# Edge weights of a graph attention kernel: one-hots weighted from PSUM, log 2 added to the score, the copy on ScalarE

**Profile.** How to read it: one execution, slowest core, us unless ns; L and a number is a source line. 1 busy time by engine, 2 the same in 40 slices (tenths; PEclk the granted TensorE clock), 3 DMA queues, 4 the chain that set the end, 5 groups by cost and what they waited for, 6 DMA issues and landing times.

```text
span 2281.2 us, 25865 instructions
## 1 busy us (share of the span) xinstructions
PE 1511.8 (66%) x8562; PEld 1424.1 (62%) x8562; DVE 848.2 (37%) x2607; ACT 354.3 (16%) x1049; POOL 1301.5 (57%) x1349
## 2 busy tenths in 40 slices
PE   6246666666768338888888878815666566666666
PEld 5236556656667237788888878714665555666666
DVE  3423333333334203333333333412444444444455
ACT  1001111111111001111111111200222222222223
POOL 3766666666661466666666666076555556666630
PEclk9995655555555557777777677955777778788778
DMA  3412222222221233333333333133333333333320
GB/s 95 128 47 59 63 65 58 62 59 61 59 63 32 77 92 96 100 105 105 106 101 104 102 101 101 33 104 90 95 96 88 93 93 96 100 97 97 101 60 6
DMA packets 113600, 187.65 MB, mean 82 GB/s; under 512 B 25977, under 2 KB 76336, under 8 KB 113448
## 3 DMA queue, kind: packets, MB, share of 16 engines
q0 software_dynamic: 56752, 148.07, 24.6%
q1 hardware_dynamic: 55624, 35.86, 5.2%
q10 hardware_dynamic: 1082, 1.99, 0.2%
HBM read 175.39 MB, written 10.86 MB: 82 GB/s over the span
## 4 chain that ended last, share of the span: by engine, by line
PE 42%; another core or an unknown queue 19%; issue 17%; DVE 13%; DVEq 3%; DMA 2%; ACT 2%; SPq 1%; ACTq 0%
PE ps L1884 20%; PE ps L1902 5%; PE ps L1872 3%; PE ps L1906 2%; DVEq L2266 2%; PE ps L1840 2%; PE ps L1863 2%; DVE mem L2213 2%; PE ps L1831 1%; DMA mem<-dloc_d 1%; PE ps L1927 1%; PE ps L1848 1%; DVE mem L2209 1%; DVE mem L2186 1%
## 5 line engine op out<-in xcount | busy, mean ns | idle before, releaser
L1608 POOL DMA_INDIRECT mem<-feats,mem x1320 | 1287.4, 975 | 876.4 <-issue 337.5
L1884 PE MATMUL ps<-mem 128*128 128x128 f32 x4400 | 847.4, 356 | 8.3 <-issue 7.5
L1884 PEld LDWEIGHTS ps<-mem 128*128 128x128 f32 x4400 | 770.5, 262 | 17.2 <-issue 10.2
L1698 ACT ACTIVATE mem<-ps 128x80 f32 (+5 forms) x660 | 202.7, 307 | 1210.3 <-PE ps L1884 593.5
L1848 PE MATMUL ps<-mem 128*72 128x48 f32 (+2 forms) x150 | 33.7, 317 | 314.0 <-DVE mem L2126 259.6
L1902 PE MATMUL ps<-mem 128*128 128x64 f32 (+3 forms) x1200 | 211.1, 339 | 42.3 <-issue 36.4
L1902 PEld LDWEIGHTS ps<-mem 128*128 128x128 f32 (+1 forms) x1200 | 201.7, 253 | 50.1 <-issue 49.7
L1848 PEld LDWEIGHTS ps<-mem 128*72 128x72 f32 (+2 forms) x150 | 22.8, 203 | 331.0 <-DVE mem L2126 272.0
L1872 PE MATMUL ps<-mem 126*128 126x4 f32 (+1 forms) x444 | 87.2, 314 | 163.5 <-issue 119.6
L1872 PEld LDWEIGHTS ps<-mem 126*128 126x128 f32 x444 | 82.1, 271 | 177.1 <-issue 127.8
L1840 PE MATMUL ps<-mem 126*128 126x24 f32 (+1 forms) x444 | 90.8, 349 | 124.4 <-issue 83.2
(11 more groups left out here) (167 smaller groups left out, 1240.1 us busy)
## 6 DMA issues: line engine op xcount, KB each, us to landing
mem<-feats,mem POOLq DMA_INDIRECT x1320
mem<-dloc_d SPq DMA_DIRECT2D x225, 63.0 KB
feats<-mem SPq DMA_DIRECT2D x24, 131.0 KB
feats<-mem SPq DMA_DIRECT2D x24, 130.0 KB
mem<-mask_d SPq DMA_DIRECT2D x49, 63.3 KB
mem<-mask_d SPq DMA_DIRECT2D x24, 94.9 KB
feats<-mem SPq DMA_DIRECT2D x5, 322.3 KB
mem<-in_x ACTq DMA_DIRECT2D x5, 312.5 KB
```

The costliest lines, as they stand in the source:

```text
L1608: pool.indirect_dma_start(out=rows[:, t, :], out_offset=None, in_=feats[l.number], in_offset=bass.IndirectOffsetOnAxis(ap=idx[:, i * TB + ...
L1698: nc.scalar.activation(o.rearrange("p (d h) w -> p d h w", h=l.H), i_, ACT.Copy).then_inc(lsem("evacuated"), 1)
L1884: last = nc.tensor.matmul(z[:, d * ZW:(d + 1) * ZW], lhsT=rows[:, 2 * p + k, d * P:(d + 1) * P], rhs=wide_weights(l, B, 2 * p + k), start= ...
```

**Timings so far.**

| | before |
| --- | --- |
| time, median of 3 runs (lowest to highest) | 2291.46 us (2288.53 to 2295.95) |
| time of the profiled execution | 2283.06 us |
| its span | 2281.2 us |
| its granted TensorE clock, mean | 0.711 |
| TensorE matmul busy | 1511.8 us (66%) |
| VectorE busy | 848.2 us (37%) |
| ScalarE busy | 354.3 us (16%) |
| GpSimd busy | 1301.5 us (57%) |

**Task.**

```python
def _gat(x, src, dst, W, a_src, a_dst, b, concat):
    h = (x @ W).reshape(n, h_, c_)
    e = (h * a_src).sum(-1)[src] + (h * a_dst).sum(-1)[dst]
    e = jnp.where(e > 0, e, 0.2 * e)
    m = jax.ops.segment_max(e, dst, num_segments=n)
    w = jnp.exp(e - m[dst])
    denom = jax.ops.segment_sum(w, dst, num_segments=n)
    alpha = w / (denom[dst] + 1e-16)
    out = jax.ops.segment_sum(h[src] * alpha[:, :, None], dst, num_segments=n)
    ...
src = jnp.concatenate([edge_index[0], loops])   # loops a second time
dst = jnp.concatenate([edge_index[1], loops])
h = elu(_gat(x, ..., True) + x @ s1W + s1b)     # 4 heads of 64
h = elu(_gat(h, ..., True) + h @ s2W + s2b)     # 4 heads of 64
h = elu(_gat(h, ..., False) + h @ s3W + s3b)    # 6 heads of 128
x = _layernorm(x + h)
```

**Patch.** The table now holds log 2 for a loop edge and 0 for any other, and a third VectorE operation of `score` adds it to the score ahead of the maximum and the exponential. VectorE's `weights`, which multiplied the turned weights by the table, is taken out. The one-hots take the turned weights straight from PSUM. ScalarE copies the same weights to SBUF, behind its copy of pair 5, for TensorE's denominators; VectorE and TensorE both wait for the semaphore `weights`, which that copy raises.

```diff
+LN2 = math.log(2.0)
 ...
     def fast_act(act):
+        def weights(B):
+            l, i = placed(B)
+            HT = 6 * groups(i) * l.H
+            act.wait_ge(lsem("weights_back"), B + 1)
+            nc.scalar.activation(wE[B % 2][:, 0:HT], ps[4][:, 128:128 + HT], ACT.Copy).then_inc(lsem("weights"), 1)
 ...
             if i == 0:
                 exponential(B)
+                weights(B)
 ...
                 if p == 5 and more:
                     exponential(B + 1)
                 evacuate(B, p, bases)
+                if p == 5 and more:
+                    weights(B + 1)
 ...
-        v.tensor_scalar(fact, ps[0][:, 0:ETILES], 1.0, None, ALU.add).then_inc(sem("dve_made"), 1)
+        v.tensor_scalar(again, ps[0][:, 0:ETILES], LN2, None, ALU.mult).then_inc(sem("dve_made"), 1)
 ...
                             ps[4][:, 0:HT].rearrange("p (t h) -> p t h", h=l.H), ALU.add).then_inc(lsem("score_sum"), 1)
-            v.wait_ge(lsem("score_sum"), B + 1)
-            v.scalar_tensor_tensor(out=scores_of(l)[:, l.H:l.H + HT], in0=sc0[:, 0:HT], scalar=SLOPE, in1=sc0[:, 0:HT],
-                                   op0=ALU.mult, op1=ALU.max).then_inc(lsem("scored"), 1)
+            v.wait_ge(lsem("score_sum"), 2 * B + 1)
+            v.scalar_tensor_tensor(out=sc0[:, 0:HT], in0=sc0[:, 0:HT], scalar=SLOPE, in1=sc0[:, 0:HT],
+                                   op0=ALU.mult, op1=ALU.max).then_inc(lsem("score_sum"), 1)
+            v.wait_ge(lsem("score_sum"), 2 * B + 2)
+            v.tensor_tensor(scores_of(l)[:, l.H:l.H + HT].rearrange("p (t h) -> p t h", h=l.H), sc0[:, 0:HT].rearrange("p (t h) -> p t h", h=l.H),
+                            wide(again[:, i * TB:i * TB + T], 2, [P, T, l.H]), ALU.add).then_inc(lsem("scored"), 1)
 ...
-        def weights(B):
-            l, i = placed(B)
-            T = 6 * groups(i)
-            HT = l.H * T
-            v.wait_ge(lsem("weights_back"), B + 1)
-            v.tensor_tensor(wE[B % 2][:, 0:HT].rearrange("p (t h) -> p t h", h=l.H), ps[4][:, 128:128 + HT].rearrange("p (t h) -> p t h", h=l.H),
-                            wide(fact[:, i * TB:i * TB + T], 2, [P, T, l.H]), ALU.mult).then_inc(lsem("weights"), 1)
-
         def weight_windows(B, g):
 ...
-            w = wE[B % 2][:, g * 6 * l.H:(g + 1) * 6 * l.H].rearrange("p (t h) -> p t h", h=l.H)
+            w = ps[4][:, 128 + g * 6 * l.H:128 + (g + 1) * 6 * l.H].rearrange("p (t h) -> p t h", h=l.H)
```

More of the change, by code:

```diff
@@ L1 @@
 from contextlib import ExitStack
+import math
 import numpy as np
@@ L1372, in fast_path @@
     idx = sb([P, ETILES], I32)
-    fact, dloc, baseB = sb([P, ETILES]), sb([P, ETILES]), sb([P, ETILES])
+    again, dloc, baseB = sb([P, ETILES]), sb([P, ETILES]), sb([P, ETILES])
     basew = sb([GR, BLKS * GB])
@@ L2260, in fast_dve @@
                 segment_max(B)
-                weights(B)
                 for g in range(GB):
@@ L2278, in fast_dve @@
                     elif p == 5:
-                        weights(B + 1)
                         weight_windows(B + 1, 0)
```

**Estimate beforehand.** No engine was taken as busy throughout: each block is a relay, with TensorE waiting for VectorE's scores. 2291.5 us plus 21 + 10 - 8 = 23 us gave about 2314 us, 8 times in 10 between 2295 and 2337.

**After the run.** Run time went up by 0.56%.

The changed kernel took 2300.65 us (median of 11 runs, 2298.15 to 2310.97), the kernel before, beside it, 2290.36 us (11 runs, 2284.94 to 2295.95): a ratio of 1.0056, 95% interval 1.0038 to 1.0074. By the medians that is 10.3 us more (0.45%), by the ratio about 13 us. The two differ because the runs of the changed kernel lie in two groups, six from 2298.15 to 2300.65 us and five from 2307.21 to 2310.97.

A forecast was written before the change was run, and what follows sets the result against it.

The forecast's parts named there:

- Reading the weights from PSUM should leave L2157's 0.95 us about as it is: At VectorE's one-hots (L2157): taking the weights from PSUM leaves their 0.95 us about unchanged; no cost was added for it.
- The addition in the score chain: VectorE's added operation ahead of TensorE's turned scores (L1848): 0.28 us per block with the handoff, 75 blocks, 21 us.
- whatever lengthens VectorE's score chain lands on TensorE at once: At the turned scores (L1848): TensorE idled for VectorE in 55 of 75 blocks, 259.6 us, so a longer chain delays it.
- The one-hots behind ScalarE's copy: One-hots wait for ScalarE's weights copy behind pair 5, start 0.4 us later, reach TensorE at L1872; a third of blocks, 10 us.
- The 8 us taken off: Deduction of 8 us for blocks where TensorE comes late for reasons of its own and hides the delay.
- the 31 us for addition and copy: Forecast sum before the deduction: 21 us for the score-chain addition plus 10 us for the later one-hots.
- The way to the other side: TensorE's idle time around L1872 and the next block's start swallows both delays: about 2290 us; chance within 0.3% was 0.14.

The follow-up runs named there:

- 72 spare copies on ScalarE: Kernel before plus, behind ScalarE's copy of pair 5, a copy of VectorE's weights to an SBUF tile nobody reads: 2296.55 us against 2296.92, ratio 0.9995.

**Why the prediction was right in its direction and wrong in its account.**

- **The outcome.** Forecast were 2314 us, 23 us more; measured were 2300.65 us, 10.3 us more (ratio 1.0056, 1.0038 to 1.0074). The direction and the range (2295 to 2337) held. The size is about half of the forecast, and the cost came mainly from a step that the prediction held to be free.
- **The main cause** is that the one-hots read the weights from PSUM. Put alone into the kernel before, that read took it from 2265.27 to 2282.32 us (ratio 1.0078, 1.0061 to 1.0095). Taken out of the whole change, on another chip, it left 1.0001 (0.9983 to 1.0019) where the whole change measured 1.0031 (1.0014 to 1.0048). Beside the kernel before at 2290.36 us the parts were not timed, so how the 1.0056 there divides is not shown. The granted TensorE clock is not the cause: it averaged 0.707 over the runs with that read alone and 0.704 over those of the kernel before beside them.
- **"Reading the weights from PSUM should leave L2157's 0.95 us about as it is"**, said of VectorE's one-hots (L2157), is the step that failed. The sentence is true of the operation: 0.94 us with PSUM, 0.95 without. What failed is that its length was taken for its whole effect. With one operand in PSUM the operation no longer holds up GpSimd, whose gathers under it went from 1.02 and 1.48 us to 0.95 and 0.94 us in one block; over the whole trace 74 of the 166 gathers that overlapped one-hots took over 0.99 us in the kernel before, and none of 160 with the read from PSUM alone. In the kernel before a gather that began under one-hots ended 0.82 us after they did (the median of 108), as if it had waited for their end. The Trainium skill says in "SBUF — State Buffer", section "SBUF: two separate sides", that VectorE with two SBUF inputs and a GpSimd operation that reads SBUF share a port pair, and that whichever starts first has it for its whole instruction; the trace agrees where the one-hots started first. Where the gather started first it shows no hold: the one-hots of layer 3 that began under a running gather took 0.94 us, like the others. In the same kernels TensorE's signal for layer 3's denominators came 2 to 3.5 us later, and `expand` (TensorE's step ahead of the next block's scores) 3.5 us.
- **How the earlier gathers and the later signals hang together stays open.** In layer 3 all six kernels traced with the read from PSUM have both, and the four without it have neither, but no run held the gathers back while it kept the read. Layers 1 and 2 are less clear: with the addition alone VectorE also waited there for late signals. In the kernel with the read alone three blocks of layer 3 had no gather under their one-hots, and there VectorE's next step followed the recorded end of the denominators by 0.04 us, as in the kernel before; in the 20 blocks ahead of them it followed by 1.4 to 3.7 us. That fits a part played by the gathers, but the three are the last of the layer and run beside no gather at all, so it doesn't show it. The late signals themselves are only seen: in the kernel with the read alone VectorE's wait at the denominators that ends in no record of the profile ("remote") is 162.8 us, and 34.9 us in the kernel before, while its wait for the heads of layer 3, later in the block, fell from 223.9 to 156.1 us. The Trainium skill, in "Perfetto Trace Analysis", section "Summary: the profiler window per engine type", says that TensorE's recorded end is an estimate and leaves out the semaphore's way; a gap of 2.54 us from the record's end to the follower in one block, against 0.04 us before, is what can be seen of it here.
- **The addition in the score chain**, forecast at 0.28 us in each of 75 blocks, is there with 0.30 us (the turned scores start 0.92 instead of 0.62 us after the scores in layer 3). Its 21 us was too much by about half or more: with the addition alone the kernel took 2273.64 us against 2262.36 (ratio 1.0037, 1.0019 to 1.0055, 8 to 11 us), and with the addition and ScalarE's copy together, on another chip, no more than the kernel before. That TensorE waits there in 55 of 75 blocks did not mean that a delay there passes to the end in full; "whatever lengthens VectorE's score chain lands on TensorE at once" is true of the wait and not of the end.
- **The one-hots behind ScalarE's copy**, forecast to start 0.4 us later and to cost 10 us, cost nothing that can be measured: with addition and ScalarE's copy, but the one-hots reading that copy, the ratio was 1.0001. Their start after the exponential moved by 0.1 us in layer 3 (from 1.63 to 1.73 us, worked out from the starts of the instructions in 17 blocks), and 72 spare copies on ScalarE measured 0.9995 (0.9980 to 1.0009). On the chip where the read alone took 2282.32 us, the read together with ScalarE's copy took 2284.27 us.
- **The 8 us taken off** for delays that TensorE hides were in the right direction; the hidden part was larger: of the 31 us for addition and copy, 8 to 13 us showed on one chip and none on the other.
- **The way to the other side**, that TensorE's idle time around the denominators swallows both delays and the time stays as it was, fits the two delays that the prediction priced on the chip where both were timed without the read from PSUM (1.0001), though no run shows that this idle time is what swallowed them. On the other chip the addition alone did cost time. Where the whole change was timed with and without the read from PSUM, that read, which the prediction gave no price, was what made it longer.

**What to carry to other kernels.**

Moving an operand from SBUF to PSUM can leave the operation's length as it was and still change when another engine's work is issued: look at the rows of GpSimd under such an operation, in both traces, before calling the move free. A wait that fell where the change was expected to add to it, and one that rose where the diff does nothing, say that the cost lies elsewhere; taking the parts of a change one by one, each alone on the kernel before, finds it. Here the parts also measured differently from chip to chip (the whole change 1.0056 and 1.0031 in two timings, and 1.0037 and 1.0092 for its two parts on a chip where the whole was not timed), so parts are to be compared beside the kernel before on one chip.

**What was not expected of the hardware.**

A gather's issue on GpSimd took 1.08 us on average where it overlapped one-hots from SBUF in the kernel before (166 of them; 0.96 us elsewhere), and 0.95 us where it overlapped one-hots from PSUM (160, in the kernel with that read alone). This is worked out from the records of both engines. The gathers that were not under one-hots stayed as they were (0.96 us on average in both kernels). The kernel before took 2262 us on one chip and 2297 us on another, 1.5% apart, and the read from PSUM, which cost 0.78% by itself on the first, makes a difference of about 0.3% to the whole change on the second (1.0031 with it, 1.0001 without).
